# Quantised attention on one core: shifted fp32 queries, roundings and units on GpSimd, clock-holding products in six places

**Trace summary.** One profiled execution on the slowest core, in us unless ns is written; L12 is line 12 of the kernel. 1 busy time (PEld: TensorE's weight loads), 2 busy tenths in 40 slices (PEclk: granted clock), 3 DMA queues, 4 the chain that ended last, 5 costly groups with the idle time before them and its releaser, 6 DMA issues.

```text
span 262.6 us, 4465 instructions
## 1 busy us (share of the span) xinstructions
PE 207.1 (79%) x1740; PEld 135.1 (51%) x1740; DVE 208.1 (79%) x472; ACT 139.3 (53%) x205; POOL 42.6 (16%) x65
## 2 busy tenths in 40 slices
PE   7899999999999999889985954075597202998985
PEld 3897435456647996646773633022262002443864
DVE  1398999997879766689569799999997888889541
ACT  2015868171256882377332779989971314269520
POOL 6020200320110113200114000066000010254000
PEclk9999999999999999999997695569657955799999
DMA  7996203000000000000000000000000000000002
GB/s 237 403 360 171 85 0 92 0 1 2 0 0 4 2 0 2 2 0 0 2 0 4 0 0 2 0 1 1 0 2 0 2 1 0 0 0 2 30 0 92
DMA packets 4361, 9.88 MB, mean 38 GB/s; under 512 B 569, under 2 KB 2169, under 8 KB 4340
## 3 DMA queue, kind: packets, MB, share of 16 engines
q1 hardware_dynamic: 3908, 9.13, 10.3%
q10 hardware_dynamic: 432, 0.47, 0.5%
HBM read 8.81 MB, written 0.79 MB: 37 GB/s over the span
## 4 chain that ended last, share of the span: by engine, by line
PE 57%; DVE 27%; ACT 6%; issue 4%; DMA 2%; POOL 2%; SPq 0%; DVEq 0%; ACTq 0%
PE bank L1437 12%; PE bank L1448 11%; PE bank L1530 6%; PE bank L1427 4%; PE bank L1386 4%; PE bank L1472 3%; DVE amc L1195 3%; PE bank L1752 3%; PE bank L1583 2%; DMA x_sb<-in_x 2%; PE bank L1700 2%; PE bank L1600 2%; DVE amc L1113 2%; PE bank L1400 2%; POOL pt L432 2%
## 5 line engine op out<-in xcount | busy, mean ns | idle before, releaser
L1448 PE MATMUL bank<-xt,ff_hl 128*128 128x512 f16 x120 | 27.5, 379 | 0.8 <-issue 0.5
L1419 PE MATMUL bank<-const_sb,amc 128*128 128x128 f32 x19 | 5.0, 314 | 25.7 <-DVE amc L1323 12.5
L483 ACT ACTIVATE pt<-bank,cols_sb,pw 128x512 f32<-128x512 f32 x24 | 18.0, 773 | 9.8 <-PE bank L1448 9.7
L826 DVE SCALAR_TENSOR_TENSOR hh<-pt,pw,hh 128x512 f16<-128x512 f32 x24 | 17.0, 746 | 3.2 <-ACT hh L473 2.8
L1448 PEld LDWEIGHTS bank<-xt,ff_hl 128*128 128x128 f16 x120 | 11.3, 98 | 14.4 <-ACT xt L459 1.0
L1496 PE MATMUL bank<-wp_sb,x_sb 128*128 128x192 f32 x96 | 16.3, 328 | 1.5 <-DMA x_sb<-in_x 1.5
L1419 PEld LDWEIGHTS bank<-const_sb,amc 128*128 128x128 f32 x19 | 2.4, 140 | 29.3 <-DVE amc L1323 12.7
L1496 PEld LDWEIGHTS bank<-wp_sb,x_sb 128*128 128x128 f32 x96 | 15.7, 192 | 2.4 <-DMA wp_sb<-in_patch_w 1.8
L1530 PE MATMUL bank<-hh,ff_hl 128*96 128x512 f16 x72 | 16.1, 380 | 0.0
L1448 PE MATMUL bank<-xt,fc_hl 128*128 128x512 f16 x60 | 13.8, 380 | 1.3 <-ACT xt L464 1.3
L1386 PE MATMUL bank<-ff_hl,eye 128*128 128x512 f16 x36 | 12.6, 499 | 1.6 <-ACT hh L689 1.6
(11 more groups left out here) (259 smaller groups left out, 505.8 us busy)
## 6 DMA issues: line engine op xcount, KB each, us to landing
x_sb<-in_x SPq DMA_DIRECT2D x7, 384.0 KB, 8.6
wide_in<-in_ff_w SPq DMA_DIRECT2D x1, 768.0 KB, 8.3
wide_in<-in_w_fc SPq DMA_DIRECT2D x1, 768.0 KB, 4.2
out<-xr SPq DMA_DIRECT2D x4, 192.0 KB, 2.0
wp_sb<-in_patch_w SPq DMA_DIRECT2D x2, 288.0 KB, 4.2
wide_out<-in_ff_w SPq DMA_DIRECT2D x1, 576.0 KB, 10.4
win_sb<-in_w_in SPq DMA_DIRECT2D x1, 576.0 KB, 14.3
wide_out<-in_w_proj SPq DMA_DIRECT2D x1, 576.0 KB, 3.8
```

The costliest lines, as they stand in the source:

```text
L483: act.activation(g32[:, n % PAIRS, :], bank[:, :], ACT.Gelu_apprx_tanh, bias=bias[:, m:m + 1], scale=scale).then_inc(s["g_ready"], 1)
L826: dve.scalar_tensor_tensor(out=hh[:, 1, m, half(h)], in0=g32[:, n % PAIRS, :], scalar=up, in1=hh[:, 0, m, half(h)], op0=ALU.mult, op1=ALU. ...
L1419: ins = pe.transpose(bank[:, 128 * (j - a):128 * (j - a) + 128], amc[:, j:j + 1].to_broadcast([128, 128]), eye)
L1448: ins = pe.matmul(bank[:, :], w[:, z, c, 128 * m:128 * m + 128], xt[:, k, half(h)], start=n == 0, stop=n == len(products) - 1)
```

**Timings so far.**

| | before |
|---|---|
| three runs, us | 261.82, 260.58, 263.41 |
| median, us | 261.82 |
| the profiled execution, us | 264.4 |
| its span, us | 262.6 |
| TensorE busy | 207.1 us (79%) |
| VectorE busy | 208.1 us (79%) |
| ScalarE busy | 139.3 us (53%) |
| GpSimd busy | 42.6 us (16%) |
| mean granted TensorE clock | 0.896 of full speed |
| share of the chain that ended last | PE 57%, DVE 27%, ACT 6%, issue 4%, DMA 2%, POOL 2% |

**Task.**

```python
def fake_quant(x, bits=8):
    qmax = float(2 ** (bits - 1) - 1)
    scale = jnp.maximum(jnp.max(jnp.abs(x)), 1e-08) / qmax
    q = jnp.clip(jnp.round(x / scale), -qmax, qmax) * scale
    return x + jax.lax.stop_gradient(q - x)

wq_in = fake_quant(w_in); wq_out = fake_quant(w_out)
q, k, v = jnp.split(jnp.einsum('bsd,ed->bse', x, wq_in), 3, axis=-1)
q = fake_quant(to_heads(q)); k = fake_quant(to_heads(k)); v = fake_quant(to_heads(v))
scores = fake_quant(jnp.einsum('bhqd,bhkd->bhqk', q, k) / jnp.sqrt(16))
attn = fake_quant(jax.nn.softmax(scores, -1))
ctx = fake_quant(merge(jnp.einsum('bhqk,bhkd->bhqd', attn, v)))
y = jnp.einsum('bsd,ed->bse', ctx, wq_out)
r = fake_quant(y) + fake_quant(x)
rn = (r - r.mean((0, 1))) / jnp.sqrt(r.var((0, 1)) + 1e-5)
return fake_quant(rn)
```

**Modification.**

- Queries are no longer rounded to int16 and cast to bf16. ScalarE scales them in fp32 and adds `SHIFT`; the low 16 bits of each word, read as fp16, are the integer plus 1536. For each block of scores a second product, of a constant -1536 with the keys, corrects them, so that there are 192 score products in place of 96.
- GpSimd rounds the normalised input and the values in fp32 in the same way, in place of three passes of ScalarE. ScalarE's block-diagonal value copies subtract the shift and stand before the exponentials, not after them.
- The units of scores, context and output are computed by GpSimd in place of VectorE.
- There are clock-holding products in six new places (3, 8, 14, 4, 8 and 5 of them), around the reductions of queries to probabilities, and those before the output products are 5 in place of 7, on a bank two tasks ahead.

```diff
         xn = xr
         qr, kr = yt, qt
         vr = x2
-        km16 = km.bitcast(BF16).rearrange("p c j t -> p (c j t)")
         xs_a = split_tokens(km_all[:].bitcast(F16).rearrange("p c j t -> p (c j t)"))
-        qi = km16[:, 0:2 * T].rearrange("p (c t) -> p c t", c=CHUNKS)
-        ki = km16[:, 2 * T:6 * T].rearrange("p (c j t) -> p c j t", c=CHUNKS, j=2)
+        km16f = km.bitcast(F16).rearrange("p c j t -> p (c j t)")
+        qs = qr[:].bitcast(F16).rearrange("p c (t two) -> p c t two", two=2)[:, :, :, 0]
+        ki = km16f[:, 2 * T:6 * T].rearrange("p (c j t) -> p c j t", c=CHUNKS, j=2)
         ci = km.bitcast(F16).rearrange("p c j t -> p (c j t)")[:, 6 * T:8 * T].rearrange("p (c t) -> p c t", c=CHUNKS)
         vdi = ff1_hl[:].bitcast(BF16).rearrange("p z c n -> p (z c n)").rearrange("p (b g d) -> p b g d", g=PAIRS, d=2 * DH)
         s16 = hh[:].bitcast(I16).rearrange("p z m t -> p (z m t)")[:, 0:HEADS * 512].rearrange("p (i n) -> p i n", n=512)
         int16s = hh[:].bitcast(I16).rearrange("p z m t -> p (z m t)")[:, HEADS * 512:]
-        q16 = int16s[0:CH, 0:2 * T].rearrange("p (c t) -> p c t", c=CHUNKS)
         k16 = int16s[0:CH, 2 * T:4 * T].rearrange("p (c t) -> p c t", c=CHUNKS)
-        v16 = int16s[:, 4 * T:4 * T + TILES * D].rearrange("p (t n) -> p t n", n=D)
-        c16, y16, r16 = q16, k16, q16
-        xi16 = int16s[:, 0:TILES * D].rearrange("p (t n) -> p t n", n=D)
+        c16 = int16s[0:CH, 0:2 * T].rearrange("p (c t) -> p c t", c=CHUNKS)
+        y16, r16 = k16, c16
+        xs16 = xn[:, :, :].bitcast(F16).rearrange("p t (n two) -> p t n two", two=2)[:, :, :, 0]
         spare = S[:, PAIRS:, :].bitcast(I16).rearrange("p i n -> p (i n)")
         win16 = spare[:, 0:2 * 3 * D].rearrange("p (c n) -> p c n", c=2)
         wout16 = spare[0:CH, 2 * 3 * D:2 * 3 * D + CHUNKS * D].rearrange("p (c n) -> p c n", c=2)
         pti = pt[:, :, :].bitcast(BF16).rearrange("p a (c n) -> p (a c) n", n=512)
-        xi = vd16[:, 0:TILES * D].rearrange("p (t n) -> p t n", n=D)
         xiT = vd16[:, 2 * TILES * D:2 * TILES * D + CHUNKS * T].rearrange("p (c t) -> p c t", c=CHUNKS)[0:CH]
         amc = sb("amc", [128, 64])
...
             pool.memset(ff1_hl[:].bitcast(F32), 0.0).then_inc(s["vdi_zero"], 1)
+            pool.wait_ge(s["scale_ready"], 1)
+            link(pool.tensor_scalar(sca[:, 4:7], sca[:, 36:39], sca[:, 0:1], None, ALU.mult))
+            pool.tensor_scalar(sca[:, 14:15], sca[:, 4:5], sca[:, 5:6], DH ** -0.5, ALU.mult, ALU.mult)
+            link(pool.tensor_scalar(sca[:, 17:18], sca[:, 9:10], sca[:, 10:11], sca[:, 2:3], ALU.mult, ALU.mult))
+            pool.tensor_scalar(sca[:, 33:34], sca[:, 17:18], TINY * DH ** 0.5, sca[:, 2:3], ALU.mult,
+                               ALU.mult).then_inc(s["units_ready"], 1)
+            pool.wait_ge(s["ki_ready"], 2)
+            pool.wait_ge(s["xscale_ready"], 1)
+            pool.tensor_scalar(xn[:, :, :], xn[:, :, :], sca[:, 12:13], SHIFT, ALU.mult, ALU.add).then_inc(s["xi_ready"], 1)
+            pool.tensor_scalar(vr[:, :, :], vr[:, :, :], sca[:, 11:12], SHIFT, ALU.mult, ALU.add).then_inc(s["v16_ready"], 1)
             pool.wait_ge(s["scale_ready"], 2)
             last = S[:, 2 * POOL_SCALED:2 * POOL_SCALED + 2, :]
             pool.tensor_scalar(last, last, sca[:, 15:16], SHIFT, ALU.mult, ALU.add).then_inc(s["s_scaled_pool"], 1)
...
                 pool.wait_ge(s["s_exp"], i + 1)
                 v = S[:, i, :].rearrange("p (a k) -> p a k", k=WIN)
                 pool.tensor_tensor(folded[:, i], v[:, :, 0:WIN // 2], v[:, :, WIN // 2:], ALU.add).then_inc(s["s_folded"], 1)
+            pool.wait_ge(s["s_rinv"], 1)
+            pool.tensor_scalar(sca[:, 20:21], sca[:, 18:19], sca[:, 6:7], None, ALU.mult)
+            link(pool.tensor_scalar(sca[:, 23:24], sca[:, 19:20], sca[:, 11:12], sca[:, 2:3], ALU.mult, ALU.mult))
+            pool.tensor_scalar(sca[:, 34:35], sca[:, 23:24], TINY, None, ALU.mult).then_inc(s["units_ready"], 1)
+            pool.wait_ge(s["scale_ready"], 4)
+            link(pool.tensor_scalar(sca[:, 28:29], sca[:, 22:23], sca[:, 23:24], sca[:, 3:4], ALU.mult, ALU.mult))
+            pool.tensor_scalar(sca[:, 42:43], sca[:, 28:29], sca[:, 13:14], None, ALU.mult)
+            pool.tensor_scalar(sca[:, 35:36], sca[:, 28:29], TINY, None, ALU.mult).then_inc(s["units_ready"], 1)
             pool.wait_ge(s["bve_ready"], 1)
             pool.tensor_tensor(brs[:], bve[:], neghalf[0:CH, 0:CHUNKS], ALU.pow).then_inc(s["brs_ready"], 1)
...
             act.wait_ge(s["scale_ready"], 1)
             for h in range(HALVES):
-                act.activation(q16[:, :, half(h)], qr[:, :, half(h)], ACT.Identity,
-                               scale=sca[0:CH, 9:10]).then_inc(s["q16_ready"], 1)
+                act.activation(qr[:, :, half(h)], qr[:, :, half(h)], ACT.Identity, bias=magic[0:CH, :],
+                               scale=sca[0:CH, 9:10]).then_inc(s["q32_ready"], 1)
             for i in range(HEADS):
                 bank = full(act, "as", i // PAIRS, i % PAIRS)
                 act.activation(S[:, i, :], bank[:, :], ACT.Copy).then_inc(s["s_raw"], 1)
-            act.wait_ge(s["xscale_ready"], 1)
-            act.activation(xi16, xn[:, :, :], ACT.Identity, scale=sca[:, 12:13]).then_inc(s["xi16_ready"], 1)
-            act.wait_ge(s["xi16_ready"], 1)
-            act.activation(xi, xi16, ACT.Copy).then_inc(s["xi_ready"], 1)
-            act.activation(v16, vr[:, :, :], ACT.Identity, scale=sca[:, 11:12]).then_inc(s["v16_ready"], 1)
+            act.wait_ge(s["vdi_zero"], 1)
+            act.wait_ge(s["v16_ready"], 1)
+            src = vr[:, :, :].rearrange("p t (g j d) -> p t g j d", g=PAIRS, j=2)
+            dst = vdi.rearrange("p (t b) g (j d) -> p t b g j d", b=2, j=2)
+            for b in range(2):
+                for j in range(2):
+                    p, q = slice(64 * b, 64 * b + 64), slice(64 * j, 64 * j + 64)
+                    act.activation(dst[q, :, b, :, j, :], src[p, :, :, j, :], ACT.Identity,
+                                   bias=unshift[p, 0:1]).then_inc(s["vi_ready"], 1)
             def scaled(p):
                 pair = S[:, 2 * p:2 * p + 2, :]
...
             for h in range(HALVES):
                 bank = full(act, "xqT", h)
                 act.activation(xiT[:, :, half(h)], bank[0:CH, :].bitcast(F16).rearrange("p (c t) -> p c t", c=CHUNKS),
-                               ACT.Copy).then_inc(s["xiT_ready"], 1)
-
-            act.wait_ge(s["vdi_zero"], 1)
-            act.wait_ge(s["v16_ready"], 1)
-            src = v16.rearrange("p t (g j d) -> p t g j d", g=PAIRS, j=2)
-            dst = vdi.rearrange("p (t b) g (j d) -> p t b g j d", b=2, j=2)
-            for b in range(2):
-                for j in range(2):
-                    p, q = slice(64 * b, 64 * b + 64), slice(64 * j, 64 * j + 64)
-                    act.activation(dst[q, :, b, :, j, :], src[p, :, :, j, :], ACT.Copy).then_inc(s["vi_ready"], 1)
+                               ACT.Identity, bias=unshift[0:CH, 1:2]).then_inc(s["xiT_ready"], 1)
             for i in range(HEADS):
                 bank = full(act, "ap", i // PAIRS, i % PAIRS)
...
                                        ALU.max, ALU.mult))
                 return dve.reciprocal(sca[:, factor:factor + n], sca[:, unit:unit + n])
-            def floor_of(base, inverse, floor):
-
-                link(dve.reciprocal(sca[:, inverse:inverse + 1], sca[:, base:base + 1]))
-                return dve.tensor_scalar(sca[:, floor:floor + 1], sca[:, inverse:inverse + 1], TINY, None, ALU.mult)
-
             step_of("qkv", 32, 36, 9).then_inc(s["scale_ready"], 1)
             dve.wait_ge(s["scale_ready"], 1)
             for h in range(HALVES):
                 link(dve.tensor_scalar(k16[:, :, half(h)], kr[:, :, half(h)], sca[0:CH, 10:11], None, ALU.mult))
                 for j in range(2):
-                    dve.tensor_scalar(ki[:, :, j, half(h)], k16[:, :, half(h)], const_sb[0:CH, 128 + j:129 + j], None,
-                                      ALU.mult)
-                dve.wait_ge(s["q16_ready"], h + 1)
-                dve.tensor_copy(qi[:, :, half(h)], q16[:, :, half(h)]).then_inc(s["qi_ready"], 1)
-
-            link(dve.tensor_scalar(sca[:, 4:7], sca[:, 36:39], sca[:, 0:1], None, ALU.mult))
-            link(dve.tensor_scalar(sca[:, 14:15], sca[:, 4:5], sca[:, 5:6], DH ** -0.5, ALU.mult, ALU.mult))
-            floor_of(14, 17, 33)
+                    ins = dve.tensor_scalar(ki[:, :, j, half(h)], k16[:, :, half(h)], const_sb[0:CH, 128 + j:129 + j],
+                                            None, ALU.mult)
+                ins.then_inc(s["ki_ready"], 1)
             def rows_of(i, n=1):
                 return S[:, i:i + n, :].rearrange("p i (a k) -> p i a k", k=WIN)
...
                 return dve.tensor_reduce(rmax[:, 2 * p:2 * p + 2, :], rows_of(2 * p, 2), AX.X, ALU.max)
             raw = mark(row_maxima(0))
+            dve.wait_ge(s["units_ready"], 1)
```

(52 more changed lines are left out.)

**Outcome.** Change in run time: -1.1%.

| | before | changed |
|---|---|---|
| median of 6 runs, us | 262.62 (260.42 to 264.28) | 259.55 (258.36 to 262.56) |
| ratio | 1 | 0.9887 (95% interval 0.9839 to 0.9936) |
| profiled execution, us | 264.4 | 259.22 |
| its span, us | 262.6 | 257.3 |

The account below looks back on a forecast made before the run. No engine is always full: serial steps through VectorE bound the kernel, and TensorE mostly waits. Gains 1.2 + 2.1 + 0.7 - 0.3 = 3.7 us, 4.2 with shorter reductions, give 257.6 us, range 254.4 to 261.0.

Parts of the forecast that it names:

- shorter reductions at the higher clock: Across the reductions: the higher clock shortens them, raising the forecast gain from 3.7 to 4.2 us.
- VectorE's casts and units before the score maxima: Before the score maxima: query casts and units leave VectorE, so the maxima start near 160.9, not 162.14, gaining 1.2 us.
- The doubled score products: At the scores: the doubled products fit, because ScalarE's twelve evictions, 6.0 us, set the pace.
- The fourteen products: After the scores: should fit under the 6.9 us maxima; might overrun by about 1 us, charged 0.3 us.
- The output products: Before the output: five early clock-holding products and shed units start the output maxima near 201.4, not 203.58, gaining 2.1 us.
- The context maxima: Behind the probability roundings: units go and a faster TensorE feeds the context maxima, gaining 0.7 us by estimate.
- The exponential stage: At the exponentials: gains nothing, since VectorE is busy throughout.
- The strongest rival: GpSimd's two roundings take twice 2.6 us, exponentials wait about 4 us, clock-holding products overrun: 266 us; slower by over 1%: 0.11.

**Why the prediction was right, and where its sum was not.**

**Main cause.** The kernel gained 1.1% (0.9887, interval 0.9839 to 0.9936) because VectorE shed casts and unit operations at three points where it sets the end of a serial step, and TensorE, at its full clock and free at the right time, no longer sets that end in its place. It takes all three parts of the change. With all clock-holding changes and no moved work the ratio was 0.9969 (0.9934 to 1.0004). With the moved work and without the six new groups it was 0.9975 (0.9935 to 1.0014). With both, but with the seven products put back before the output products, it was 0.9971 (0.9928 to 1.0014). None of the three is clear of no change. The moved work added to the clock-holding changes brings 0.8 points, 2.2 us. From the last maximum of the queries to that of the output these two traces differ by 2.3 us (46.14 against 48.46 us): 0.65 us up to the scores, 0.73 us up to the context and 0.94 us up to the output. The pieces of the moved work had no runs of their own. What each gives is read from the traces.

Below, a stretch runs from the last maximum of one whole-tensor rounding to that of the next.

**The size.** Forecast were 257.6 us from 261.8, which is 4.2 us. Measured were 3.0 us from 262.62, with 259.55 us inside the range. The steps summed to 3.7 us, and shorter reductions at the higher clock were to bring 0.5 us more. The four stretches gave 4.06 us in the two traces, about 1 us more than the time. Two steps failed. The 0.5 us for shorter reductions did not come. The TensorE product that spreads the maxima took 0.32 us in both traces at the probabilities and at the context, and 0.48 us in place of 0.32 at the output. The other step was to take the one trace of before as the usual execution. In 31 executions the spans of the kernel before had a group of 22 at 258.8 to 260.9 us and one of 9 at 261.5 to 263.0, and the trace, 262.6 us, is of the second. The six spans of the changed kernel lie apart in the same way (256.5 to 257.8 us, then 259.5 and 260.7), and its trace, 257.3 us, is of the shorter ones. So the two traces differ by 5.3 us where the medians differ by 3.1 us, and of these 5.3 us 1.25 lie ahead of the change.

That a part of the 4.06 us is absent in most executions is argued, not shown. Three things speak for it. With only the five products moved the stretches were 1.4 us shorter than in the trace of before, in an execution of the usual 260.2 us, and the ratio was 0.9997. With only the six groups they were 1.9 us shorter, at a ratio of 1.0003, though in a trace 1.35 us below that kernel's own median. And if an execution of the kernel before of 260.1 us, the median of the shorter group, had the stretches of the trace, it would have to reach the queries' reduction at 154.0 us, which is earlier than in any of the eight traces (154.41 to 156.47 us). Which stretches are shorter in it stays open, since a second trace of the kernel before had 262.0 us and the same stretches within 0.02 us.

**VectorE's casts and units before the score maxima, 1.2 us.** Right in mechanism, a little too large. From the first key rounding to the score maxima it took 3.57 us (156.29 to 159.86) in place of 4.60 (157.54 to 162.14), so the gain is 1.0 us. VectorE's own work took 0.2 us longer than forecast, and the wait for a score eviction behind it was the 0.3 us forecast. The doubled score products fitted as forecast: ScalarE's twelve evictions took 5.99 us in both traces.

**The fourteen products, charged 0.3 us.** Right. They took 4.7 us, mostly at a clock of 0.50, and ended only at 168.17 us, where the maxima had been ready at 166.97. Most of that was hidden, since VectorE takes row maxima for 1.21 us in between. In the changed kernel with the seven products put back the same fourteen started 0.7 us earlier, and this stretch took 12.79 us in place of 13.16, so the overrun costs 0.37 us. That the size came out so near is partly luck, as the two executions of the same program up to there differ by it. Without the fourteen the stretch was no shorter, 13.21 us, because the six groups were gone together and the score products ran at the lower clock.

**The output products, 2.1 us.** Right for this trace. The output maxima started 2.11 us earlier after the context's last maximum (3.22 us in place of 5.33), and 0.2 us of it went to the slower spreading behind them, so that the stretch is 1.90 us shorter. The reason given was half of it. The prediction took the saving as one of place. With the seven products put back alone the kernel lost 0.8 points and the stretch 1.8 us, but in that trace the clock stood at 1.00 until TensorE had idled for 1.69 us, and fell while the products ran. The five products shorten this gap to 1.20 us, and the clock stayed at 1.00. That the gap is what brings the clock down is argued, not shown: in the kernel before with only the six groups added, TensorE idled 1.62 us at the same place and the seven products still took 1.68 us. VectorE's five unit operations ahead of the output maxima, 1.0 us, cap the gain: with the five products moved and the units left, the stretch was 7.30 us, and with the units gone too 6.52 us.

**The context maxima, 0.7 us.** Under-sized. It was 1.16 us: 0.51 us of units, and the rest TensorE's waits at the lower clock. Each alone gives less. With the units gone and the clock at 0.57 the stretch was 12.62 us, no shorter than before. With the units left it was 12.17 us in three kernels alike, each with the five products moved, the six groups added, or both.

**The exponential stage, nothing.** This step was wrong. The stage gained 0.35 us in each kernel with the six groups (15.02 and 15.03 us) and nothing without them (15.36 to 15.53 us). Before, the chain ran there through ScalarE's exponentials and GpSimd's folds, with the first exponential at 173.15 us behind products at half clock. With the groups it ran through VectorE alone once the first scores were scaled. VectorE was busy but not full: before, it worked 8.26 of the 8.80 us from 169.2 to 178.0.

**The strongest rival, GpSimd twice as slow beside VectorE.** It did not happen. The two roundings took 1.54 us each for 1,536 elements, not 2.6, and VectorE's maxima beside them kept their 1,210 ns. ScalarE's value copies started at 164.49 us, where the rival had 171.3. The Trainium skill, page "GPSIMD Engine Reference", section "Specifications", says that GpSimd and VectorE share their SBUF interfaces and contend when VectorE is in a two-port performance mode or reads two SBUF inputs. The trace agrees as far as it goes: the maxima read one input and took 1,210 ns beside GpSimd against 1,211 ns before, without it. No run has GpSimd's roundings alone.

**The clock.** The Trainium skill, page "TensorE: Matmul & The Clock Gate", section "Wait — 56ns, not 53.3ns?", gives 426.7 and 215.7 ns from start to start of products of 512 columns at the two levels. The traces agree. Before, the weight loads of the seven products stood about 0.43 us apart (200.23, 200.66 and 201.08 us), where the granted clock was 0.50. At 1.00 five such products took 1.24 us and seven took 1.68 us, which is 0.22 us for one more.

**What to carry to other kernels.**

- In a chain of serial steps, list for each wait everything that ends within a microsecond of it. VectorE's units and TensorE's slow transposes stood side by side here, and taking away either one alone gave at most 0.3%, not clear of nothing.
- Clock-holding products help when they run in an idle gap and end before the next real product, and they save time only if nothing else ends the step there: in the kernel before, neither the six groups alone (1.0003) nor the five moved products alone (0.9997) changed the time. Start them with the wait itself, on a bank that is already free. On the next task's bank the seven started 1.69 us later.
- Before you price a change by one trace, compare its span with those of all executions. Here the mean clock did not tell the longer executions from the shorter ones, and the two traces differed by 5.3 us where the medians differed by 3.1.

**What the hardware showed that I had not expected.**

- The same program up to the queries' reduction took 155.22 us in one execution and 156.47 in another, with the granted clock from 142 to 147.5 us at 0.69 and 0.50.
- GpSimd's multiply and add was not linear in the elements: 1.73 us for 128x1024 fp32 and 1.54 us for 128x1536 fp32, both in place, though beside different work of VectorE. One-element operations took 0.2 to 1.8 us on GpSimd, against 0.15 to 0.23 us on VectorE. They cost nothing here because they end before VectorE needs them.
- Clock-holding products don't always hold. In the kernel before with all of them the clock was 0.50 from 187 to 191 us, and in the changed kernel, with the same groups of them, 1.00 from 184.4 to 194.2 us.
